# Self-attention in a decoder layer: the second half's scores for four waves at once, and V projected behind the first transposition

### Which function is being tuned?

```python
q = (x @ Wq).reshape(b, t, 32, 16).transpose(0, 2, 1, 3)
k = (x @ Wk).reshape(b, t, 8, 16).transpose(0, 2, 1, 3)
v = (x @ Wv).reshape(b, t, 8, 16).transpose(0, 2, 1, 3)
q, k = _apply_rope(q, cos, sin), _apply_rope(k, cos, sin)
scores = einsum('bhqd,bhkd->bhqk', q, repeat(k, 4)) / sqrt(16)
attn = softmax(where(causal, min, scores))
ctx = einsum('bhqk,bhkd->bhqd', attn, repeat(v, 4))
x = _layernorm(x + ctx.transpose(0, 2, 1, 3).reshape(b, t, 512) @ Wo)
...
x = _layernorm(x + cross_attention(x, context))
x = _layernorm(x + ffn(x))
```

### Which lines change?

The four maxima of the first half follow one another on VectorE, and the four exponentials on ScalarE. V's projection stands behind the first transposition of probabilities. The second half's scores are issued for four waves at once. VectorE copies waves 0 and 5, where it copied 1, 3 and 5; ScalarE copies the other six.

```diff
--- before.py
+++ after.py
@@ -229,7 +229,7 @@
 
             return bank[1][:, T:2 * T] if c < 2 else bank[2][:, 0:T] if c == 2 else bank[5][:, 0:T]
 
-        DVE_WAVES = (1, 3, 5)
+        DVE_WAVES = (0, 5)
         ACT_WAVES = [w for w in range(NS) if w not in DVE_WAVES]
 
         def PT_COPIED(w):
@@ -672,17 +672,16 @@
             scores(0, range(NS // 2))
             transpose_k(1)
             project_q(1, (2, 3))
+            transpose_probs(0)
             project_v()
-            transpose_probs(0)
-            transpose_q(1)
             transpose_probs(1)
             masked((4, 5))
-            scores(1, (0, 1))
             transpose_probs(2)
+            transpose_q(1)
+            masked((6, 7))
+            scores(1, range(NS // 2))
+            transpose_probs(3)
             weigh_values(0)
-            transpose_probs(3)
-            masked((6, 7))
-            scores(1, (2, 3))
             transpose_probs(4)
             weigh_values(1)
             transpose_probs(5)
@@ -889,11 +888,12 @@
             keys_in_blocks()
             exponentials(0)
             exponentials(1)
-            probs_copy(0)
             exponentials(2)
             exponentials(3)
+            probs_copy(1)
             probs_copy(2)
             exponentials(4)
+            probs_copy(3)
             exponentials(5)
             probs_copy(4)
             exponentials(6)
@@ -1153,22 +1153,19 @@
             dve.wait_ge(k_ready, 1)
             rope_k(0)
             rope_k(1)
-            negated_maximum(0)
-            negated_maximum(1)
+            for wave in range(NS // 2):
+                negated_maximum(wave)
+            probs_copy(0)
+            values_in_blocks()
             rope_q(1)
-            values_in_blocks()
-            negated_maximum(2)
             queries_scaled(1)
-            negated_maximum(3)
-            probs_copy(1)
             negated_maximum(4)
             negated_maximum(5)
             attn_normalized(0)
-            probs_copy(3)
             negated_maximum(6)
             negated_maximum(7)
+            probs_copy(5)
             attn_normalized(1)
-            probs_copy(5)
             attn_normalized(2)
             attn_normalized(3)
             dve.wait_ge(proj_ready, 1)
```

### What does the profiler show before the change?

The page is one execution under the profiler, slowest core; times in us unless marked ns, Lnnn a source line. Parts: engine busy times, 40 slices in busy tenths (PEclk is TensorE's granted clock), DMA queues, the critical chain, the costliest instruction groups (busy, mean ns, idle before and its releaser), DMA issues.

```text
span 135.3 us, 2509 instructions; the slowest of 8 cores (133.8 to 135.3 us)
## 1 busy us (share of the span) xinstructions
PE 128.1 (95%) x844; PEld 104.3 (77%) x844; DVE 86.5 (64%) x211; ACT 95.6 (71%) x234; POOL 105.4 (78%) x109
## 2 busy tenths in 40 slices
PE   7988999999999999999999999999999999999940
PEld 1755867567888889898898899888999889875730
DVE  0024988575522466877867777788897878728852
ACT  4002897895798899999788887999987544415371
POOL 7000579989999999999999999999999999940000
PEclk9999999999999999999999999999999999999996
DMA  3747998998845844834844743746657000000002
GB/s 114 206 137 193 170 380 251 384 320 310 310 111 237 295 128 201 310 116 194 310 145 169 310 148 165 315 133 213 274 194 260 25 0 0 0 0 5 0 0 78
DMA packets 5682, 24.06 MB, mean 178 GB/s; under 512 B 675, under 2 KB 1955, under 8 KB 3366
## 3 DMA queue, kind: packets, MB, share of 16 engines
q1 hardware_dynamic: 5382, 23.75, 51.3%
q10 hardware_dynamic: 288, 0.15, 0.4%
HBM read 23.64 MB, written 0.26 MB: 177 GB/s over the span
## 4 chain that ended last, share of the span: by engine, by line
PE 88%; DMA 5%; DVE 3%; issue 1%; SPq 1%; ACT 0%; DVEq 0%; ACTq 0%
PE bank L398 58%; PE bank L389 13%; DMA wq<-in_wq 5%; PE bank L498 3%; PE bank L753 3%; PE bank L476 2%; PE bank L420 2%; PE bank L525 2%; PE bank L413 1%; PE bank L465 1%; PE bank L739 1%; DVE share_of L1039 1%; PE bank L743 1%; PE bank L437 1%; PE bank L757 1%
## 5 line engine op out<-in xcount | busy, mean ns | idle before, releaser
L360 POOL TENSOR_TENSOR wl<-raw,wh 128x512 fp32r<-128x512 f32 x72 | 90.1, 1307 | 0.9 <-ACT wh L770 0.4
L770 ACT ACTIVATE wh<-raw 128x512 fp32r<-128x512 f32 x66 | 36.6, 634 | 0.5 <-PE bank L398 0.5
L770 ACT ACTIVATE xpth<-bank 128x512 fp32r<-128x512 f32 x16 | 9.6, 599 | 11.7 <-PE bank L389 11.6
L398 PE MATMUL bank<-wh,xtl 128*128 128x512 f32 x40 | 17.0, 426 | 0.0
L398 PE MATMUL bank<-wh,xth 128*128 128x512 f32 x40 | 15.7, 394 | 0.0
L398 PE MATMUL bank<-wl,xth 128*128 128x512 f32 x40 | 15.7, 393 | 0.0
L858 ACT ACTIVATE bank<-bank,xmax 128x256 f32<-128x256 f32 x32 | 14.4, 452 | 0.0
L1132 DVE TENSOR_SCALAR xp<-bank,xsum 128x256 f32<-128x256 f32 x32 | 14.0, 480 | 0.6
L979 DVE TENSOR_TENSOR xptl<-bank,xpth 128x512 fp32r<-128x512 f32 x16 | 11.0, 688 | 3.7 <-ACT xpth L770 3.7
L1123 DVE TENSOR_REDUCE xmax<-bank 128x2 f32<-128x512 f32 x16 | 11.0, 686 | 3.7 <-PE bank L398 3.7
L398 PE MATMUL bank<-wl,xoh 128*128 128x512 f32 x32 | 12.9, 404 | 0.0
(11 more groups left out here) (158 smaller groups left out, 288.6 us busy)
## 6 DMA issues: line engine op xcount, KB each, us to landing
raw<-in_stream SPq DMA_DIRECT2D x17, 1024.0 KB, 6.0
raw<-in_stream SPq DMA_DIRECT2D x4, 512.0 KB, 10.8
wq<-in_wq SPq DMA_DIRECT2D x4, 256.0 KB, 4.1
wo<-in_wo SPq DMA_DIRECT2D x1, 1024.0 KB, 11.5
raw<-in_lora SPq DMA_DIRECT2D x1, 528.0 KB, 4.1
wkv<-in_wkv SPq DMA_DIRECT2D x2, 256.0 KB, 5.8
xt<-in_xt SPq DMA_DIRECT2D x1, 256.0 KB, 3.4
cx_raw<-in_context SPq DMA_DIRECT2D x1, 256.0 KB, 5.3
```

Of the source, the lines that this page charges most:

```text
L360: pool.tensor_tensor(piece(wl, n, j), piece(raw, n, j), piece(wh, n, j).bitcast(F32), ALU.subtract).then_inc(w_split, 1)
L398: mm = pe.matmul(o, l, r, start=(first and i == 0), stop=(last and i == len(ops) - 1), skip_group_check=True)
L770: return act.activation(o, i, ACT.Copy, scale=scale)
```

### How fast was the old version?

| quantity | value |
| --- | --- |
| median of 3 runs | 136.99 us (136.84 to 137.07) |
| profiled execution, its own time | 137.14 us |
| its span on the slowest core | 135.3 us |
| TensorE busy | 128.1 us (95%) |
| GpSimd busy | 105.4 us (78%) |
| ScalarE busy | 95.6 us (71%) |
| VectorE busy | 86.5 us (64%) |

### What was predicted before the run?

ScalarE's softmax chain bounds self-attention, then full TensorE and GpSimd: fifth exponentials plus 2.15 us, exponentials' end plus 1.9, 0.2 back, so about 1.7 us later; forecast 138.7 us, range 137.7 to 139.7.

### What happened to the run time?

New time over old: 1.0094, so slower.

The kernel after the change takes 138.32 us (median; 137.96 to 139.31), the kernel before took 137.04 us in the same comparison: a ratio of 1.0094, 95% interval 1.0069 to 1.0118, so about 1.3 us slower. Times in this document are medians of fast runs; one of the ten runs with V ahead, 139.19 us, counts as slow and is left out.

What follows compares the result with a forecast made beforehand.

Steps and rivals of the forecast that it cites:

- the scores wait behind the fourth exponentials and the mask: Self-attention's second half: all four waves' scores follow the mask of waves 6 and 7, after fourth exponentials at 18.3 to 19.4 us.
- V's place: Self-attention's first half: V's copy ends at 17.5 us, second transposition at 18.2, fourth exponentials at 19.4, against 19.2 before.
- The start of the fifth wave's exponentials: ScalarE, self-attention's second half: these start at 22.05 us, not 19.90, plus 2.15 us.
- the forecast steps up to here: Self-attention: first transposition 15.6 us, V done 17.2, its copy 17.5, second transposition 18.2, fourth exponentials 18.3 to 19.4.
- transposed queries and their scaling: Ahead of the second half's scores: with scaling about 0.4 us and scores 1.15 us, all end at about 21.3 us.
- The run from there to the end of the exponentials: ScalarE, second half: four exponentials and two copies take about 5.75 us, ending at 27.8 us instead of 25.9, plus 1.9.
- The saved block of scores: TensorE, second half: one block saved; two pairs take 1.06 us each, the first four waves together took 1.15 us.
- The 0.2 us from VectorE's copy of wave 5: End of self-attention's softmax: this copy no longer delays the last transposition, 0.2 us back.
- The passing on: From 31.5 to 120 us: TensorE and GpSimd are full, so no slack absorbs the delay of about 1.7 us.

### Why was the prediction right in direction and size, and where steps missed?

**The main cause.** The kernel became 1.3 us slower (138.32 against 137.04 us) because the second half's scores start 7.43 us behind the first scores instead of 5.13 us, and with them the fifth wave's exponentials 9.29 instead of 7.38 us behind, 1.91 us later, while ScalarE waits 1.34 us in front of them. Two things hold the scores. The four at once have to wait for the mask of waves 6 and 7, which waits for the fourth wave's exponentials, and these for the second transposition and V's copy. And the queries they need are transposed on TensorE only behind V, the second and the third transposition of probabilities, at 18.41 us; their rotation, on VectorE behind four maxima, a copy of probabilities and V's copy, had ended at 18.12 us. Both are through at nearly the same time: the mask at 19.38 us and the scaled queries at 19.24 us, with the scores at 19.39 us.

**Each gate holds by itself.** That the scores wait behind the fourth exponentials and the mask was predicted, and holds: issuing four at once as the only change made the kernel take 138.1 against 136.8 us, with the queries ready 2.3 us ahead of the scores. But the prediction leaned on this gate and took the queries as one link behind it, where they are a second gate. Putting pairs back in the changed kernel won nothing (138.53 us): the scores waited 0.61 us for the queries and started where they had, 7.44 us behind the first. Which of the queries' two late places, on TensorE or on VectorE, costs more was not tried.

**V's place.** The prediction had the fourth wave's exponentials wait for the second transposition, and that for V's copy. The trace has this wait, 0.74 us. With V ahead again it vanished, the fifth wave's exponentials started 0.68 us earlier, and the kernel took 137.65 against 136.8 us. On cores where V's weights were in time the stretch from the first scores to cross-attention's first matmul was 0.69 us shorter, about half of the 1.33 us lost. The scores still started 6.75 us behind the first ones there, and not 5.13, which is the rest.

**The start of the fifth wave's exponentials.** Predicted plus 2.15 us, measured plus 1.91. Counted from the first scores, the forecast steps up to here were met within 0.1 us: V's copy ended at 5.0 us forecast and 4.97 measured, the second transposition at 5.7 and 5.74, the fourth wave's exponentials at 6.9 and 6.98. Between these and the scores the prediction left 21.3 - 1.15 - 19.4 = 0.75 us, for transposed queries and their scaling. It was 19.39 - 18.94 = 0.45 us, as both ran beside the exponentials and only a mask was left to do.

**The run from there to the end of the exponentials.** Predicted about 5.75 us for four waves of exponentials and two copies, measured 26.62 - 21.25 = 5.37 us. This term was mis-sized: a copy between exponentials is shown busy for 0.62 us, but the next exponentials start 22.75 - 22.27 = 0.48 us behind it, and a wave of exponentials busy for 1.14 us is followed after 22.27 - 21.25 = 1.02 us. The Trainium skill ("ScalarE: Activation LUTs", What ACT_TABLE_LOAD costs) says that ScalarE's instructions issued back to back overlap by about 93 ns; here the overlap shown is 0.12 to 0.18 us, so the trace agrees with the overlap and puts it somewhat higher.

**The saved block of scores.** The prediction gave it no value on the path, and that missed. Putting the second block back cost 0.54 us in the changed order, because the transposition of wave 4 stands behind it and ScalarE waited 0.43 us there to copy it. A block of two waves took 1.13 us and one of four 1.15 us. The Trainium skill ("TensorE: Matmul & The Clock Gate", Why this matters for your kernels) says that matmuls with few rows, each in a row group of its own, run concurrently; the four waves at once cost almost nothing more than two here, as that has it. Before, exponentials five to eight took 25.89 - 19.90 = 5.99 us, after 5.37: about 0.6 us is given back, where the prediction counted 5.99 - 5.75 = 0.24 us.

**The 0.2 us from VectorE's copy of wave 5.** The prediction gave them back, as the last transposition would no longer wait for that copy. It doesn't, but they did not come back. The copy now stands ahead of the second normalized product, which ended at 27.29 us. By the program the third group of sums needs that product; it started at 27.55 us, though TensorE was free at 27.32. The profile names a ScalarE copy there that the program doesn't have it wait for, so this cause is argued and not shown. From the last exponential to the keys it is 5.09 us after and 5.05 before. The four profiled kernels with the copy in its new place have 5.08 to 5.11 us on nearly all cores, the three with it in the old one 5.04 to 5.07: one wait became another.

**The passing on.** The prediction saw no slack from 31.5 us on in which the delay could vanish; the shift between the two chains of waits is 0.77 us at 45 us and 0.76 us at 132 us. The total came out as 1.91 - 0.62 + 0.04 = 1.33 us against 2.15 - 0.24 - 0.2 = 1.7 predicted. That the sum is near is in part luck: the start was 0.24 us and the run 0.38 us too dear, and the 0.2 us of the copy, counted as won, took 0.24 us of that back.

### What carries over to other kernels?

A batch is as late as its last input: saving a block of work on an engine that fills its time around others can be worth less than the wait which the batch adds to its first member. Here the block was worth 0.54 us, and the four at once as the only change cost 1.47 us. Before moving work on one in-order engine, list what stands behind it on the others: V's projection moved by one place held a transposition, through it the fourth wave's exponentials, and the queries' rotation and transposition besides. When two waits end together, undoing one shows nothing, so each has to be tried from the kernel before as well as from the one after.

### What did the runs show of the hardware?

V's weights sometimes land late on single cores, and where V stands decides whether that is felt. With V ahead of the first transposition in the changed kernel, two of eight cores waited for them (0.29 and 0.46 us) and their stretch from the first scores to the keys was 19.60 and 19.76 us where the others had about 19.06; with pairs of scores besides, one core waited 0.68 us and had 20.53 us against 19.60; in the kernel before, one core waited 0.42 us and had 18.71 against 18.42 us. In the three profiled kernels with V behind, no core waited for them. As the slowest core sets the time, the spread of the runs with V ahead was also wider, 136.92 to 138.12 us in nine, where the kernel before had 136.62 to 137.32 us in thirteen, though the runs don't show that this alone widens it.

Busy times on ScalarE add up to more than the time they fill: a wave's four exponentials and a copy are shown busy for 1.14 + 0.62 = 1.76 us and take 22.75 - 21.25 = 1.50 us. Sums from single rows' busy times come out too long by that.
